# Graph attention with a pre-norm on one core: the last two groups of x arrive transposed and are normalised along the partitions

**Profile.** The page is one execution under the profiler, slowest core; times in us unless marked ns, Lnnn a source line. Parts: engine busy times, 40 slices in busy tenths (PEclk is TensorE's granted clock), DMA queues, the critical chain, the costliest instruction groups (busy, mean ns, idle before and its releaser), DMA issues.

```text
span 803.6 us, 16611 instructions
## 1 busy us (share of the span) xinstructions
PE 798.7 (99%) x6644; PEld 796.9 (99%) x6644; DVE 560.0 (70%) x951; ACT 355.9 (44%) x636; POOL 411.9 (51%) x367
## 2 busy tenths in 40 slices
PE   9999999999999999999999999999999999999998
PEld 8999999999999999999999999999999999999998
DVE  7869666667666766767666766767676676676664
ACT  6764444434444443434344344434444434443375
POOL 4556638091652908256290734719164470916573
PEclk9999999999999999999999999999999999999999
DMA  8522323333333434333242433333333342333300
GB/s 259 198 78 78 115 82 123 93 113 105 100 106 82 135 94 113 93 99 116 83 125 93 120 97 96 111 92 112 96 110 105 96 116 89 110 104 96 91 27 14
DMA packets 46398, 83.57 MB, mean 104 GB/s; under 512 B 5616, under 2 KB 8304, under 8 KB 46320
## 3 DMA queue, kind: packets, MB, share of 16 engines
q1 hardware_dynamic: 45744, 81.71, 34.0%
q10 hardware_dynamic: 576, 0.79, 0.3%
HBM read 78.25 MB, written 4.23 MB: 103 GB/s over the span
## 4 chain that ended last, share of the span: by engine, by line
PE 97%; DVE 1%; DMA 0%; POOL 0%; issue 0%; SPq 0%; DVEq 0%; POOLq 0%
PE ps L415 51%; PE ps L527 15%; PE ps L528 15%; PE ps L529 15%; PE ps L407 1%; DMA x_pair<-in_x 0%; DVE stats L699 0%; POOL rstd L325 0%; DVE x_pair L718 0%; DVE hT L726 0%; DVE x_res L805 0%; DVE x_res L794 0%; DVE mean_var L705 0%; DVE p_lo L785 0%; PE ps L502 0%
## 5 line engine op out<-in xcount | busy, mean ns | idle before, releaser
L415 PE MATMUL ps<-qhl,hT 128*128 128x256 f32 x3072 | 407.9, 283 | 0.0
L415 PEld LDWEIGHTS ps<-qhl,hT 128*128 128x128 f32 x3072 | 383.8, 190 | 0.1
L527 PE MATMUL ps<-v,p_hi 128*128 128x258 f32 x1024 | 290.6, 284 | 0.3 <-DVE p_lo L785 0.3
L528 PE MATMUL ps<-v,p_lo 128*128 128x258 f32 x1024 | 288.9, 282 | 0.0
L529 PE MATMUL ps<-v,p_hi 128*128 128x256 f32 x1024 | 288.2, 281 | 0.0
L672 ACT CAST p_hi<-ps 128x512 fp32r<-128x512 f32 x256 | 150.5, 588 | 262.9 <-PE ps L529 261.3
L383 POOL TENSOR_TENSOR ring_a<-ring_a,m_row 128x512 f32<-128x512 f32 x179 | 226.5, 1305 | 15.8 <-ACT m_row L678 15.1
L740 DVE TENSOR_TENSOR ring_a<-ps,ring_a 128x512 f32<-128x512 f32 x179 | 123.4, 690 | 117.7 <-PE ps L415 116.6
L527 PEld LDWEIGHTS ps<-v,p_hi 128*128 128x128 f32 x1024 | 194.5, 190 | 0.9 <-DVE p_lo L785 0.7
L528 PEld LDWEIGHTS ps<-v,p_lo 128*128 128x128 f32 x1024 | 194.7, 190 | 0.0
L529 PEld LDWEIGHTS ps<-v,p_hi 128*128 128x128 f32 x1024 | 193.4, 189 | 0.0
(11 more groups left out here) (82 smaller groups left out, 333.7 us busy)
## 6 DMA issues: line engine op xcount, KB each, us to landing
ring_a<-in_adj SPq DMA_DIRECT2D x179, 256.0 KB, 2.7
ring_b<-in_adj SPq DMA_DIRECT2D x77, 256.0 KB, 2.6
x_res<-in_x SPq DMA_DIRECT2D x16, 256.0 KB, 2.9
out<-x_res SPq DMA_DIRECT2D x15, 256.0 KB, 2.0
x_pair<-in_x SPq DMA_DIRECT2D x5, 512.0 KB, 3.8
term_row<-term_spill SPq DMA_DIRECT2D x14, 128.0 KB, 3.4
x_third<-in_x SPq DMA_DIRECT2D x2, 512.0 KB, 5.0
w_all<-in_w ACTq DMA_DIRECT2D x2, 257.0 KB, 3.9
```

The costliest lines, as they stand in the source:

```text
L415: last = nc.tensor.matmul(dst, lhs(a, ib), rhs(c, ib), start=(n == 0), stop=(n == 3 * DB - 1))
L527: nc.tensor.matmul(ps[:, at, 0:VW], hi, v[:, n, 0:VW], start=(n == 0), stop=False)
L528: nc.tensor.matmul(ps[:, at, 0:VW], lo, v[:, n, 0:VW], start=False, stop=False)
```

**Timings so far.**

| | before |
|---|---|
| time, median of 3 runs | 805.69 us (805.27 to 805.72) |
| time of the profiled execution | 805.38 us |
| its span | 803.6 us |
| PE (TensorE) busy | 798.7 us, 99% |
| DVE (VectorE) busy | 560.0 us, 70% |
| ACT (ScalarE) busy | 355.9 us, 44% |
| POOL (GpSimd) busy | 411.9 us, 51% |
| chain that ended last, PE's share | 97% |

**Computes.**

```python
def _layernorm(x, axis=-1, eps=1e-05):
    m = jnp.mean(x, axis=axis, keepdims=True)
    v = jnp.var(x, axis=axis, keepdims=True)
    return (x - m) / jnp.sqrt(v + eps)

h = jnp.maximum(_layernorm(x, axis=-1), 0.0)      # x: (4096, 256)
q, k, v = h @ Wq.T + bq, h @ Wk.T + bk, h @ Wv.T + bv
a = q @ k.T / sqrt(256) + adj + adj               # adj: (4096, 4096)
out = x + softmax(a, axis=-1) @ v
```

**Patch.** Groups 6 and 7 of x are no longer normalised with rows on the partitions. Each comes in twice, into the space of `hT` that its result will take: as rows (for mean and variance) and already transposed by the host (`x_turned`). GpSimd gathers a group's means and reciprocal deviations, VectorE turns them in 32 by 32 squares, SyncE stores them to a DRAM scratch and loads them back as rows that all partitions hold. GpSimd subtracts the mean row (`centre`), VectorE cuts at zero and multiplies by the deviation row (`scale_late`), ScalarE writes the high part, VectorE the low part (`late_lo`). The sixteen TensorE transposes of these groups are gone, and `MAXES` lags more. The semaphores, the constants and the small buffers are left out below.

```diff
...
     TURNED = (0, BLOCKS - 1)
-    MAXES = (1, 1, 2, 4, 6, 9, 12, 2 * GROUPS - 1)
-
+    LATE = GROUPS - x_turned.shape[0]
+    ROWS = 3
+    MAXES = (1, 1, 1, 2, 5, 8, 11, 2 * GROUPS - 1)
+
+    row_spill = [nc.dram_tensor(f"row_spill{n}", [2 * GT, P], f32, kind="Internal").ap() for n in range(GROUPS - LATE)]
     term_spill = [nc.dram_tensor(f"term_spill{n}", [TILES, P], f32, kind="Internal").ap() for n in range(2)]
...
+        with ExitStack() as unsplit:
+            h_plain = sb("h_plain", [P, 2, DB, TILES * P], f32, unsplit)
         hT = sb("hT", [P, 2, DB, TILES * P], f32r)
...
             x_third = sb("x_third", [P, GT, D], f32, later)
-            sb("between", [P, 3, BANK], f32, later)
+            key_rows = sb("key_rows", [P, ROWS, GT * P], f32, later)
             v_full = sb("v_full", [P, 2, 2, D], f32, later)
...
+        def moments_of(g):
+            return mean_var[:, g % XB if g < LATE else XB + g - LATE]
+
+        def keys_of(a, g):
+            return hT[:, a, :, g * GT * P:(g + 1) * GT * P]
+
+        def plain_keys(a, g):
+            return h_plain[:, a, :, g * GT * P:(g + 1) * GT * P]
+
+        def key_row(g, a):
+            n = 2 * (g - LATE) + a
+            return key_rows[:, n % ROWS, :].rearrange("p (one n) -> p one n", one=1).broadcast_to([P, DB, GT * P])
+
+        def rows_loaded(g, a):
+            n = 2 * (g - LATE) + a
+            return s_row[n % ROWS], 16 * (n // ROWS + 1)
+
+        def x_tile(g, j):
+            if g < LATE:
+                return rows(g)[:, j]
+            return h_plain[:, 0, j // 2, (g * GT + j % 2 * 2) * P:(g * GT + j % 2 * 2 + 2) * P]
+
         def part_of(p):
...
+            def load_late(g):
+                sp.dma_start(plain_keys(0, g), x_groups[g].rearrange("p (b t) d -> p b (t d)", b=DB))\
+                    .then_inc(s_xn[g - LATE], 16)
+
+            def load_turned(g):
+                sp.dma_start(plain_keys(1, g), x_turned[g - LATE]).then_inc(s_xt[g - LATE], 16)
+
+            def spill_moments(g):
+                n = g - LATE
+                sp.wait_ge(s_mturn, n + 1)
+                for c in range(P // 32):
+                    sp.dma_start(row_spill[n][:, 32 * c:32 * c + 32], moments_turned[32 * c:32 * c + 2 * GT, n])\
+                        .then_inc(s_rsp[n], 16)
+
+            def load_key_row(g, a):
+                n = 2 * (g - LATE) + a
+                sp.wait_ge(s_rsp[g - LATE], 16 * (P // 32))
+                if n >= ROWS:
+                    sp.wait_ge((s_cen, s_hf)[(n - ROWS) % 2], (n - ROWS) // 2 + 1)
+                sp.dma_start(key_rows[:, n % ROWS, :], bass.AP(row_spill[g - LATE].tensor, a * GT * P, [[0, P], [1, GT * P]]))\
+                    .then_inc(s_row[n % ROWS], 16)
+
             for j in range(GT):
...
                 load_adj(s)
-            for g in range(2, GROUPS):
+            for g in range(2, LATE):
                 load_x(g)
...
                 load_adj(2 * g - 1)
+                if g + 2 >= LATE:
+                    load_late(g + 2)
+            for g in range(LATE, GROUPS):
+                load_turned(g)
+                load_adj(2 * g - 2)
+                spill_moments(g)
+                load_adj(2 * g - 1)
+                for a in range(2):
+                    load_key_row(g, a)
             for s in range(2 * GROUPS - 2, FIRST):
...
             sp.wait_ge(s_bmm, 1)
-            sp.wait_ge(s_ht, DB * (GROUPS - 1))
+            sp.wait_ge(s_hf, GROUPS - LATE)
+            sp.wait_ge(s_ht, DB * (LATE + 1))
             for s in range(FIRST, RING - 2):
...
                     pool.wait_ge(s_off, p - 1)
-                nc.gpsimd.tensor_scalar(minus_mean[:, at], mean_var[:, g % XB, at, 0], -1.0, 0.0, ALU.mult, ALU.add)\
+                nc.gpsimd.tensor_scalar(minus_mean[:, at], moments_of(g)[:, at, 0], -1.0, 0.0, ALU.mult, ALU.add)\
                     .then_inc(s_mm, 1)
...
                     .then_inc(s_off, 1)
+
+            def gather_moments(p):
+                g = part_of(p)[0]
+                n = g - LATE
+                pool.wait_ge(s_ve, p + 1)
+                pool.wait_ge(s_mz, 1)
+                nc.gpsimd.tensor_tensor(moments[:, n, GT:2 * GT], var_eps[:, :], minus_half[:, :], ALU.pow).then_inc(s_rstd, 1)
+                nc.gpsimd.tensor_scalar(moments[:, n, 0:GT], moments_of(g)[:, :, 0], 1.0, 0.0, ALU.mult, ALU.add)\
+                    .then_inc(s_mean, 1)
+
+            def centre(g):
+                pool.wait_ge(s_xt[g - LATE], 16)
+                pool.wait_ge(*rows_loaded(g, 0))
+                x_turned_here = plain_keys(1, g)
+                nc.gpsimd.tensor_tensor(x_turned_here, x_turned_here, key_row(g, 0), ALU.subtract).then_inc(s_cen, 1)
...
             for g in range(GROUPS):
+                if LATE <= g + 1 < GROUPS:
+                    centre(g + 1)
                 v_lo(g, 0)
...
                 v_lo(g, 1)
-                if g + XB < GROUPS:
+                if g + XB < LATE:
                     make_rstd(g + XB + 1)
+                if LATE <= g + XB + 1 < GROUPS:
+                    gather_moments(g + XB + 2)
...
                 project_v(g, 0)
-                if g + 1 < GROUPS:
+                if g + 1 < LATE:
                     transpose_h(g + 2)
...
                 g, tiles = part_of(p)
+                if g >= LATE:
+                    act.wait_ge(s_hf, g - LATE + 1)
+                    nc.scalar.copy(keys_of(0, g), plain_keys(1, g)).then_inc(s_hhi, 1)
+                    return
                 act.wait_ge(s_ht, DB * p + DB)
...
                     q_hi(1)
-                if g + 2 < GROUPS:
+                if g + 2 < LATE:
                     normalize(g + 3)
...
                     dve.wait_ge(s_x0[j], 16)
+                elif j == 0 and g >= LATE:
+                    dve.wait_ge(s_mv, g + 1)
+                    dve.wait_ge(s_xn[g - LATE], 16)
                 elif j == 0:
...
                     dve.wait_ge(s_x[g % XB], 16 * (g // XB + (1 if g % XB else 0)))
-                nc.vector.bn_stats(stats[:, j], rows(g)[:, j]).then_inc(s_stat, 1)
+                nc.vector.bn_stats(stats[:, j], x_tile(g, j)).then_inc(s_stat, 1)
...
                 for j in tiles:
-                    last = nc.vector.bn_aggr(mean_var[:, g % XB, j], stats[:, j])
+                    last = nc.vector.bn_aggr(moments_of(g)[:, j], stats[:, j])
                 last.then_inc(s_mv, 1)
...
                 at = slice(tiles[0], tiles[-1] + 1)
-                nc.vector.tensor_scalar(var_eps[:, at], mean_var[:, g % XB, at, 1], EPS, 1.0, ALU.add, ALU.mult)\
+                nc.vector.tensor_scalar(var_eps[:, at], moments_of(g)[:, at, 1], EPS, 1.0, ALU.add, ALU.mult)\
                     .then_inc(s_ve, 1)
...
                 for j in tiles[:by_vector(p)]:
-                    last = nc.vector.tensor_scalar(rows(g)[:, j], rows(g)[:, j], mean_var[:, g % XB, j, 0:1],
+                    last = nc.vector.tensor_scalar(rows(g)[:, j], rows(g)[:, j], moments_of(g)[:, j, 0:1],
                                                    rstd[:, g % XB, j:j + 1], ALU.subtract, ALU.mult)
                 last.then_inc(s_norm2, 1)
+
+            def turn_moments(g):
+                n = g - LATE
+                dve.wait_ge(s_rstd, g + 2)
+                dve.wait_ge(s_mean, n + 1)
+                nc.vector.transpose(moments_turned[:, n], moments[:, n]).then_inc(s_mturn, 1)
+
+            def scale_late(g):
+                dve.wait_ge(s_cen, g - LATE + 1)
+                dve.wait_ge(*rows_loaded(g, 1))
+                x_turned_here = plain_keys(1, g)
+                nc.vector.scalar_tensor_tensor(x_turned_here, x_turned_here, 0.0, key_row(g, 1), ALU.max, ALU.mult)\
+                    .then_inc(s_hf, 1)
+
+            def late_lo(g):
+                dve.wait_ge(s_hhi, g + 2)
+                nc.vector.tensor_tensor(keys_of(1, g), plain_keys(1, g), keys_of(0, g).bitcast(f32),
+                                        ALU.subtract).then_inc(s_hlo, 1)
...
                     h_lo(g + 2)
-                if g + XB < GROUPS:
+                early = g + XB if g + XB < LATE else g + XB + 1
+                if early < GROUPS:
                     for j in range(GT):
-                        tile_stats(g + XB, j)
-                    part_stats(g + XB + 1)
-                if 1 < g < GROUPS - 1:
+                        tile_stats(early, j)
+                    part_stats(early + 1)
+                if LATE <= early - 1 < GROUPS:
+                    turn_moments(early - 1)
+                if 1 < g < LATE - 1:
                     h_lo(g + 2)
+                elif LATE <= g + 1 < GROUPS:
+                    scale_late(g + 1)
                 first, behind = MAXES[g - 1], MAXES[g]
...
                 add_adj(2 * g)
+                if g + XB + 1 == LATE:
+                    for j in range(GT):
+                        tile_stats(LATE, j)
+                    part_stats(LATE + 1)
+                if LATE <= g + 1 < GROUPS:
+                    late_lo(g + 1)
```

(19 more changed lines are left out.)

**After the run.** New time over old: 1.0071, so slower.

| | before | after |
|---|---|---|
| time, median | 805.54 us (805.27 to 805.72, 6 runs) | 811.33 us (811.07 to 811.45, 6 runs) |
| ratio | | 1.0071, 95% interval 1.0060 to 1.0082 |
| span of the profiled execution | 803.6 us | 809.3 us |
| PE, DVE, ACT, POOL busy | 798.7, 560.0, 355.9, 411.9 us | 799.5, 568.0, 352.1, 418.0 us |

A forecast was written before the change was run, and what follows sets the result against it. The prediction took TensorE to bound the kernel where the change acts; -1.76 us for transposes, waits of +2.2 and +1.9, summed to +2.4, and 0.3 for hold-ups gave 808.4 us, range 804.6 to 811.2.

The forecast's parts named there:

- The saving: On TensorE, sixteen transposes fewer for groups 6 and 7 give back 1.76 us, 0.22%.
- The chain for group 6: Serial work from GpSimd's centring to VectorE's late low part takes 8.0 us from group 5's start; TensorE waits about 2.2 us.
- The chain for group 7: Starts behind v's low part again, whose ScalarE copies stand behind the first high part; TensorE waits 1.9 us.
- the 0.3 that was added for hold-ups: If scaling and v's low part slow each other, each TensorE wait grows by up to 1 us; 0.3 added.
- The maxima ... follow TensorE as before: Maxima, the first block's turn and later blocks keep following TensorE, so nothing is won back after the waits.
- The other side: GpSimd reaches centring early enough that the chain ends before TensorE asks: 803.9 us; faster by over 0.2% had chance 0.15.
- The transfers of the rows over DRAM: Rows for the late groups have two groups' time to go over DRAM, so no wait for them was expected.

**Why the direction of the prediction was right and its size wrong.**

The kernel went from 805.5 to 811.3 us; predicted was 808.4, in a range of 804.6 to 811.2. The main cause is that the change puts GpSimd into the chain that each late group (6 and 7, those that arrive transposed) needs before TensorE may project its v, and that GpSimd's work there and VectorE's hold each other up. With centring (the subtraction of the mean) and GpSimd's low parts of v both left out, the same kernel took 804.07 us, 7.3 us less; with centring alone left out it took 808.45 us, with the low parts of v alone 807.78.

**The saving.** The prediction gave 1.76 us for sixteen transposes fewer (two times 0.88 us of TensorE's loads). It held: with GpSimd out of the way the time was 1.5 us below the kernel before (ratio 0.9982, 95% interval 0.9972 to 0.9991), and group 7's v began at 57.11 instead of 58.74 us.

**The chain for group 6.** The prediction let it start behind the preceding low part of v, 1.6 us after TensorE's start of group 5, and gave a wait of 2.2 us. It measured 3.0. The start was right (46.96 against 45.60, 1.4 us). Mis-sized were centring, 2.85 for 2.5 us, and above all scaling, 2.20 for 1.1 us. With the low part of v moved out of the way, behind VectorE's late low part, scaling took 1.23 us and the wait was 2.0 us. A small part is in the price itself: the 1.1 us is a mean over two shapes, and at the full 1024 columns the operation it was read from took 1.22 us before the change (7 of the 9).

**The chain for group 7.** The prediction treated it as a second round like the first and gave 1.9 us. The rounds form a loop: centring group 6 (46.96), scaling (49.84), the high part on ScalarE (52.07), the copies of v behind it (to 54.26), v's low part on GpSimd (54.33 to 56.02), centring group 7 (55.98). That is 9.0 us for one round against 5.76 us that TensorE needs for a group without transposes (four blocks of twelve matmuls, a dozen each). The wait of 1.7 us shows only a part of these 3.3 us, because TensorE came late to it: it had lost 1.4 us at half clock. Group 7's v began 17.8 us after group 5's, and the prediction's sum had twice four dozens and waits of 2.2 and 1.9, or 15.6 us. These 2.2 us, less the 0.3 that was added for hold-ups, are the larger part of the 2.9 by which the prediction of 808.4 was short; the stop of 0.6 us below is the next, and some 0.4 us stay unassigned.

**The step that failed.** "If scaling and v's low part slow each other, each wait grows by up to 1 us; I add 0.3." The term for hold-ups was mis-sized. It happened in both rounds, 1.0 us each, because v's low part stands right behind centring in GpSimd's order and is ready by then: scaling and it started within 0.1 us of each other both times. It was no risk to be weighed but the fixed order of the program. The term also named one pair of operations only. GpSimd was held up too (centring 2.85 us, and 2.39 with VectorE out of its way; the low part of v ahead of it 1.69 for 1.2), and so are VectorE's maxima of the logits: with the low parts of v short, two maxima beside a centring took 3.64 instead of 1.48 us, and TensorE still waited 1.6 and 1.9 us. The trace of before already held the sign. Two maxima took 1.48 us where GpSimd's low part of v began together with the second of them and was itself held up (1.75 us for 1.20), and 2.28 us where it began about 0.2 us before the second. From the timeline of the kernel before (start, us, engine, line, what, count [idle before]):

```profile
51.78 1.48 DVE L752 TENSOR_TENSOR acc<-acc,ring_a 128x512 f32<-128x512 f32 x2
...
52.56 1.75 POOL L341 TENSOR_TENSOR v<-v_full,v 128x512 fp32r<-128x512 f32 x1 [2.79 <-ACT row_terms L628]
...
58.41 2.28 DVE L752 TENSOR_TENSOR acc<-acc,ring_a 128x512 f32<-128x512 f32 x2
...
58.94 1.20 POOL L341 TENSOR_TENSOR v<-v_full,v 128x512 fp32r<-128x512 f32 x1 [2.54 <-ACT row_terms L628]
```

**"The maxima ... follow TensorE as before".** This missed too. In the last group two maxima instead of one stand before the low part of the next queries. Beside GpSimd they took 2.28 us, and TensorE waited 0.6 us for the addition of unit 14, which it had not done before. The new lag alone does not make this stop: with the same lag and the low parts of v short it was gone. No run put the old lag back, so how much is due to the lag stays open.

**Left out of the sum: the clock.** The granted clock was 0.50 (1.2 GHz) for about 3 us after TensorE's 3.0 us stop, and two dozens took 4.3 us of loads for 2.9. With the stop filled by matmuls the clock stayed at 1.00 there, and the time did not fall (812.11 us): group 7 was ready at 63.49 us, against 63.44 without the fill. A slow clock between two waits is paid out of the second wait. Behind the last wait it costs time: in the filled kernel the clock fell behind group 7's wait, two dozens took 4.4 us for 2.9, the stop of 0.6 us for the addition of unit 14 went in exchange, and the kernel took 0.8 us more than without the fill. TensorE: Matmul & The Clock Gate, a page of the Trainium skill (What's actually happening), says that a monitor sets the rate by how busy the array has recently been; this case agrees, as the fall moved with the idle stretch.

**The other side.** The way to a faster kernel was that GpSimd gets to centring early enough. The prediction gave 803.9 us for it, near the 804.07 us with centring and the low parts of v left out. Moving centring up one low part of v did not reach it: 810.78 us. It is not the start alone; in the earlier place the two centrings stretched a maximum of VectorE (2.30 for 0.68 us) and group 6's own low part (2.89 for 1.21 us). The transfers of the rows over DRAM were not waited for in the changed kernel, as the prediction had it.

**What to carry to other kernels.**

Work taken from a saturated engine is worth its time only if what replaces it is ready when that engine asks: lay out one round of the new chain over all engines, in program order, and compare its length with the busy engine's time per round (here 9.0 against 5.76 us). Price an operation by what runs beside it: an operation with both inputs in SBUF on VectorE next to one of GpSimd took nearly the sum of the two (2.20 us for 1.23 and 1.19), not the longer one. A filled wait or a saved slow stretch ahead of another wait gave nothing back here; ask which wait is the last.

**What the runs showed of the hardware.**

VectorE with two operands in SBUF and GpSimd took turns, and who started first kept its time. Scaling 1024 columns: 1.21 to 1.23 us alone or when first, 2.20 us when a low part of v of 1.19 us began 0.07 us ahead of it. GpSimd in turn: 1.67 instead of 1.2 us when VectorE was first. VectorE's additions with one operand in PSUM kept 0.68 us beside centring. The Trainium skill, SBUF — State Buffer (Who interferes with whom), states the same rule: a VectorE instruction with two SBUF inputs contends with a GpSimd instruction that reads SBUF, the shared port pair is an exclusive lock and the order of issue decides which of the two blocks, and a VectorE instruction with at most one SBUF input, outside the two-port modes, does not contend. The traces agree in all three points, by the numbers above.

In this stage the granted clock fell to 0.50 once in each of four profiled executions, each time behind the longest stop of TensorE's loads for a late group (3.0 us in the changed kernel, 3.2 with its first wait filled, 3.4 with the low part of v moved back, 3.9 with centring moved up), and it came back to 1.00 while TensorE worked on at half clock.
